# Graph network on one core: layer 2's end, layer 3's table and the output taken bank by bank from PSUM, weights of layer 3 loaded earlier, one register load for two batches in layer 0

## The diff under test

Layer 0's edge sum loads the windows of two batches (32 places of the table) into registers at once, ahead of the first of them, and adds the 13 tiles of a batch without a further load. In layer 2's last round TensorE also adds the bias and X (through the identity) to the accumulator before the edges, forms W2f Wu and W2b Wu, and VectorE forms the biases' share of h Wu; the weights of layer 3 are loaded in the first round. The accumulator of PSUM is one for layers 2 and 3. Layer 3's table stage takes the layer norm's statistics from PSUM with bn_stats, and ScalarE and VectorE write the normed windows bank by bank; TensorE transposes a bank, ScalarE copies it, TensorE makes the products of two windows, VectorE adds the constant and a store takes two windows. stage_directional first makes (1 + eps) X Wu and adds it to the biases' share, and copies the first accumulator out with both engines. stage_output copies, transposes and multiplies bank by bank with the folded weights, and the result is normed and stored bank by bank. After the edge sum the diff also zeroes the layer 0 table of places once at the start, and the layer 2 work array shares memory with the windows of its table.

```diff
+def node_stats(nc, v, step, S, window, six, st, n, own=None):
+    for w in range(NW):
+        last = nc.vector.bn_stats(six[:, w, :], window(w))
+    step(last)
+    total, apart, var, shift = (st[:, k, :] for k in range(4))
+    step(nc.vector.tensor_tensor(total, six[:, :, 1], six[:, :, 4], ALU.add))
+    step(nc.vector.tensor_tensor(apart, six[:, :, 1], six[:, :, 4], ALU.subtract))
+    step(nc.vector.tensor_tensor(var, six[:, :, 2], six[:, :, 5], ALU.add))
+    step(nc.vector.scalar_tensor_tensor(apart, apart, F / 4.0, apart, ALU.mult, ALU.mult))
+    step(nc.vector.tensor_tensor(var, var, apart, ALU.add))
...
+    nc.vector.tensor_scalar(var, var, 1.0 / F, EPS, ALU.mult, ALU.add).then_inc(S["var_made"].sem, 1)
+    v.wait_ge(S["root_made"].sem, S["root_made"].n + n + 1)
+    step(nc.vector.reciprocal(var, var))
...
+    nc.vector.scalar_tensor_tensor(shift, total, -0.5, var, ALU.mult, ALU.mult).then_inc(S["norm_ready"].sem, 1)
+    return var, shift
...
+            wins = None
             def batch(b, h, i):
-                for g, (s, e) in enumerate(GROUPS):
-                    win = some_offsets(pe, K["tab0"][1:2, :], b * BP + s, e - s, (NW - 1) * P)
-                    if g == 0:
-                        need(pe, S["onehot_made"], b + 1)
-                        need(pe, S["rest_made"], b + 1)
-                        need(pe, S["messages_made"], b + 1)
-                    for u in range(s, e):
-                        last = nc.tensor.matmul(acc[:, ds(win[u - s], P)], msg[:, h, u, :], oh[:, h, u, :], start=False,
-                                                stop=True, skip_group_check=True)
+                nonlocal wins
+                if h == 0:
+                    wins = some_offsets(pe, K["tab0"][1:2, :], i * (2 * BP), 2 * BP, (NW - 1) * P)
+                win = wins[h * BP:h * BP + B]
+                need(pe, S["onehot_made"], b + 1)
+                need(pe, S["rest_made"], b + 1)
+                need(pe, S["messages_made"], b + 1)
+                for u in range(B):
+                    last = nc.tensor.matmul(acc[:, ds(win[u], P)], msg[:, h, u, :], oh[:, h, u, :], start=False,
+                                            stop=True, skip_group_check=True)
...
+                if l == 0:
+                    for dst, src in late:
+                        sp.dma_start(dst, src).then_inc(S["late_in"].sem, 16)
+                    sp.wait_ge(S["zeroed"].sem, S["zeroed"].n + 1)
+                    for dst, src in K["wide_loads"]:
+                        sp.dma_start(dst, src).then_inc(S["wide_in"].sem, 16)
...
+                if l == L - 1:
+                    v.wait_ge(S["late_in"].sem, 16 * len(late))
+                    for i in range(2):
+                        nc.vector.tensor_scalar(columns[:, i, :], K["ones"][:, :], K["b2_col"][:, i:i + 1], None, ALU.mult)\
+                            .then_inc(S["columns_made"].sem, 1)
+                    step(nc.vector.tensor_scalar(K["eps"][:, :], K["eps"][:, :], 1.0, None, ALU.add))
+                    nc.vector.tensor_scalar(K["Wu_own"][:, :], K["Wu"][:, :], K["eps"][:, 0:1], None, ALU.mult)\
+                        .then_inc(S["columns_made"].sem, 1)
+                    step(nc.vector.tensor_scalar(K["req_b"][:, :], K["ones"][0:EAD, :], K["req"][:, 0:1], None, ALU.mult))
+                    step(nc.vector.tensor_tensor(K["deg_b"][:, :], K["deg"][:, :], K["deg_f"][:, :], ALU.subtract))
+                    v.wait_ge(S["shares_made"].sem, 1)
+                    own = K["own"]
+                    for w in range(NW):
+                        made = nc.vector.scalar_tensor_tensor(own[:, w, :], bank[:, F:2 * F], K["deg_b"][:, w:w + 1],
+                                                              K["bu"][:, :], ALU.mult, ALU.add)
+                    step(made)
...
-            step(nc.vector.tensor_tensor(X, X, over_w(bias_row[:, :], NW), ALU.add))
-            step(nc.vector.tensor_tensor(X, X, ps[:, 0:ACC].rearrange("p (w f) -> p w f", f=F), ALU.add))
-            layer_norm(nc, v, step, S, X, big[:, :, :], st, 0)
...
+                    if l == L - 1:
+                        rooted = nc.tensor.matmul(ps[:, w * F:(w + 1) * F], K["ident"][:, :], K["X"][:, w, :],
+                                                  start=False, stop=True, skip_group_check=True)
+                if l == L - 1:
+                    pe.wait_ge(S["late_in"].sem, 16 * len(late))
+                    for i in range(2):
+                        made = nc.tensor.transpose(bank[:, i * F:(i + 1) * F], K["W2"][:, i, :], K["ident"][:, :])
+                    made.then_inc(S["w2_turned"].sem, 1)
+                    pe.wait_ge(S["w2_back"].sem, 1)
+                    for i in range(2):
+                        made = nc.tensor.matmul(bank[:, i * F:(i + 1) * F], w2T[:, i * F:(i + 1) * F], K["Wu"][:, :],
+                                                start=True, stop=True)
+                    made.then_inc(S["fold_made"].sem, 1)
+                    pe.wait_ge(S["fold_back"].sem, 1)
+                    pe.wait_ge(S["columns_made"].sem, 3)
+                    for i in range(2):
+                        made = nc.tensor.matmul(bank[:, i * F:(i + 1) * F], columns[:, i, :], K["Wu"][:, :],
+                                                start=True, stop=True)
+                    made.then_inc(S["shares_made"].sem, 1)
...
+        def _(act):
+            root(nc, act, S, st[:, 2, :], 0)
+            act.wait_ge(S["norm_ready"].sem, n0 + 1)
+            for i in NORM_ACT:
+                for w in windows_of(i):
+                    last = nc.scalar.activation(X[:, w, :], ps[:, w * F:(w + 1) * F], ACT.Identity, scale=st[:, 2, w:w + 1],
+                                                bias=st[:, 3, w:w + 1])
+                last.then_inc(S["normed"].sem, 1)
+            for i, (c, e) in enumerate(BANKS):
+                act.wait_ge(S["x_turned"].sem, i + 1)
+                nc.scalar.activation(UT[:, c:e], ps[:, c:e], ACT.Copy).then_inc(S["x_back"].sem, 1)
+        @block.tensor
+        def _(pe):
+            nc.tensor.matmul(ps[:, BANK7:BANK7 + 2 * F], K["req_b"][:, :], K["Wr"][:, :], start=True, stop=True)\
+                .then_inc(S["const_ready"].sem, 1)
+            for i in range(len(BANKS)):
+                mine, name = (NORM_ACT, "normed") if i in NORM_ACT else (NORM_DVE, "normed_v")
+                pe.wait_ge(S[name].sem, mine.index(i) + 1)
+                for w in windows_of(i):
+                    last = nc.tensor.transpose(ps[:, w * P:(w + 1) * P], X[:, w, :], K["ident"][:, :])
+                last.then_inc(S["x_turned"].sem, 1)
+            pe.wait_ge(S["const_made"].sem, 1)
+            for j, ws in enumerate(turns):
+                pe.wait_ge(S["x_back"].sem, max(min(j, 7), ws[-1] // 4 + 1))
+                if j >= 8:
+                    pe.wait_ge(S["t_taken"].sem, j - 7)
+                for k, w in enumerate(ws):
+                    last = nc.tensor.matmul(ps[:, at(j) + k * 2 * F:at(j) + (k + 1) * 2 * F], UT[:, w * P:(w + 1) * P],
+                                            K["W1fb"][:, :], start=True, stop=True)
+                last.then_inc(S["t_made"].sem, 1)
         @block.vector
         def _(v):
             step = Chain(v, S["vector_steps"])
...
             v.wait_ge(S["const_ready"].sem, 1)
-            nc.vector.tensor_tensor(const[:, :], pc[:, 0:2 * F], b1[:, :], ALU.add).then_inc(S["const_made"].sem, 1)
+            nc.vector.tensor_tensor(const[:, :], ps[:, BANK7:BANK7 + 2 * F], K["b1fb"][:, :], ALU.add)\
+                .then_inc(S["const_made"].sem, 1)
+            scale, shift = node_stats(nc, v, step, S, lambda w: ps[:, w * F:(w + 1) * F], six, st, 0)
+            v.wait_ge(S["norm_ready"].sem, n0 + 1)
+            for i in NORM_DVE:
+                for w in windows_of(i):
+                    last = nc.vector.tensor_scalar(X[:, w, :], ps[:, w * F:(w + 1) * F], scale[:, w:w + 1], shift[:, w:w + 1],
+                                                   ALU.mult, ALU.add)
+                last.then_inc(S["normed_v"].sem, 1)
+            v.wait_ge(S["const_made"].sem, 1)
+            for j, ws in enumerate(turns):
+                v.wait_ge(S["t_made"].sem, j + 1)
+                if j >= TR:
+                    v.wait_ge(stored[j % TR].sem, 16 * (j // TR))
+                nc.vector.tensor_tensor(y[:, j % TR, 0:len(ws), :],
+                                        ps[:, at(j):at(j) + len(ws) * 2 * F].rearrange("p (w f) -> p w f", f=2 * F),
+                                        const[:, :].unsqueeze(1).to_broadcast([P, len(ws), 2 * F]), ALU.add)\
+                    .then_inc(S["t_taken"].sem, 1)
...
+            for i, (c, e) in enumerate(BANKS):
+                v.wait_ge(S["base_made"].sem, i + 1)
+                nc.vector.tensor_tensor(K["own_f"][:, c:e], acc[:, c:e], K["own_f"][:, c:e], ALU.add)\
+                    .then_inc(S["base_taken"].sem, 1)
...
```

(146 more changed lines are left out.)

214 lines of the change are left out of this document (75 added, 139 removed), and 2 rows, old and new, of the table SIGNALS.

## The program it belongs to

```python
x = _layernorm(x + L0(x, edges, edge_attr_2))    # edge MLP, batch norm, segment_sum, division by counts
x = _layernorm(x + L1(x, edges))                 # GCN, batch norm
x = _layernorm(x + L2(x, edges, edge_type_8))    # three relational rounds: 8 relations
x = _layernorm(x + L3(x, edges, edge_attr_16))

def _directional_msg(x, src, dst, edge_attr, req, W1, b1, W2, b2, n_nodes):
    m = jnp.concatenate([x[src], edge_attr, req_e], axis=-1)
    h = jax.nn.relu(m @ W1 + b1) @ W2 + b2
    return jax.ops.segment_sum(h, dst, num_segments=n_nodes)
# L3: first half of the edges with W1f, b1f, W2f, b2f; second half with W1b, b1b, W2b, b2b
h = (1.0 + eps) * x_self + h_in + h_out
return jax.nn.relu(h @ Wu + bu)
# L2, one round: mean of x[src] over each (dst, relation), times W[relation], + x @ root + bias
```

## The kernel as it stood

| | us |
|---|---|
| time before, median of 3 (lowest to highest) | 7672.66 (7670.03 to 7673.53) |
| the profiled execution's own time | 7681.53 |
| its span | 7679.8 |
| busy: PE / DVE / ACT / POOL | 4121.9 / 3702.3 / 1044.4 / 4621.7 |
| granted TensorE clock, mean | 0.679 |
| layer 0's edge sum, first to last matmul start (L1601) | 2194.3 to 2528.1 |
| last sums of layer 2, vector's add of them starts (L2057) | 6415.78 |
| next gather stage's vector work starts (L2232) | 6513.89 |
| last accumulator of layer 3, its copy starts (L2261) | 7570.02 |

### One profiled run, no edit

One profiled execution on the slowest core, in us unless ns is written; L12 is line 12 of the kernel. 1 busy time (PEld: TensorE's weight loads), 2 busy tenths in 40 slices (PEclk: granted clock), 3 DMA queues, 4 the chain that ended last, 5 costly groups with the idle time before them and its releaser, 6 DMA issues. The chain is left out here.

```text
span 7679.8 us, 95643 instructions
## 1 busy us (share of the span) xinstructions
PE 4121.9 (54%) x24285; PEld 3515.2 (46%) x24286; DVE 3702.3 (48%) x8367; ACT 1044.4 (14%) x2174; POOL 4621.7 (60%) x4811
## 2 busy tenths in 40 slices
PE   1045835565667688577777832334433334555554
PEld 0023625555555577467666632333333332445453
DVE  8999786666655577734444322222222222233233
ACT  1000002222223433211111100000000001111111
POOL 4777767777720100067777477776677773776771
PEclk6555556666689799766666766666666665777777
DMA  2000003333354100122222322222222221222220
GB/s 69 10 2 2 2 4 103 104 106 107 107 149 156 36 0 0 43 81 52 52 52 52 101 52 52 52 52 63 92 52 52 52 52 43 57 58 53 57 58 25
DMA packets 422876, 443.80 MB, mean 58 GB/s; under 512 B 313978, under 2 KB 330450, under 8 KB 422542
## 3 DMA queue, kind: packets, MB, share of 16 engines
q0 software_dynamic: 152688, 264.85, 13.7%
q1 hardware_dynamic: 261154, 124.92, 6.0%
q10 hardware_dynamic: 8928, 52.83, 1.8%
HBM read 340.09 MB, written 108.53 MB: 58 GB/s over the span
## 5 line engine op out<-in xcount | busy, mean ns | idle before, releaser
L1997 POOL DMA_INDIRECT Y_rows<-scratch_Y,rel_rows x2352 | 2261.8, 962 | 1488.6 <-DMA scratch_Y<-Y_window 772.4
L2114 PE MATMUL acc<-Y_rows,onehot 128*128 x5040 | 980.0, 382 | 1438.7 <-SPq L1947 1352.5
L2114 PEld LDWEIGHTS acc<-Y_rows,onehot 128*128 128x128 f32 x5040 | 945.8, 293 | 1466.8 <-issue 1466.7
L2046 DVE TENSOR_SCALAR onehot<-col,loc,edge_weight 128x128 f32<-128x128 f32 x2520 | 667.2, 367 | 1532.0 <-PE acc L2114 1516.7
L2225 POOL DMA_INDIRECT T_rows<-scratch_T,dir_rows x784 | 755.7, 964 | 340.4 <-issue 246.0
L1343 POOL DMA_INDIRECT Q_rows<-scratch_Q,rows x806 | 764.3, 948 | 267.5 <-issue 222.9
L915 POOL DMA_INDIRECT scratch_rec<-scatter_recs,scatter_rows x782 | 773.3, 989 | 250.3 <-issue 231.4
L1495 PE MATMUL psum_h<-PN,onehotT 128*128 x1612 | 519.1, 463 | 410.4 <-ACT attr_termsT L1450 212.8
L1495 PEld LDWEIGHTS psum_h<-PN,onehotT 128*128 128x128 f32 x1612 | 421.1, 320 | 474.0 <-issue 437.6
L2317 PE MATMUL acc<-w1e_wide,attrT 112*128 112x128 f32 x1568 | 300.7, 348 | 372.8 <-DVE messages L2247 342.8
L2317 PEld LDWEIGHTS acc<-w1e_wide,attrT 112*128 112x128 f32 x1568 | 265.4, 253 | 399.0 <-DVE messages L2247 354.7
(11 more groups left out here) (462 smaller groups left out, 6571.1 us busy)
## 6 DMA issues: line engine op xcount, KB each, us to landing
scratch_c<-c_gamma ACTq DMA_DIRECT2D x62, 832.0 KB
c_in<-scratch_c SPq DMA_DIRECT2D x62, 832.0 KB, 4.5
scratch_Y<-Y_window SPq DMA_DIRECT2D x75, 512.0 KB, 2.6
Y_rows<-scratch_Y,rel_rows POOLq DMA_INDIRECT x2352
slots<-scratch_rec SPq DMA_DIRECT2D x806, 2.0 KB
Q_rows<-scratch_Q,rows POOLq DMA_INDIRECT x806
T_rows<-scratch_T,dir_rows POOLq DMA_INDIRECT x784
scratch_rec<-scatter_recs,scatter_rows POOLq DMA_INDIRECT x782
```

What stands on the lines that cost most here:

```text
L1997: nc.gpsimd.indirect_dma_start(rows[:, to, :], None, table, bass.IndirectOffsetOnAxis(ap=K["rel_rows"][:, t:t + 1], axis=0))\
L2046: made = nc.vector.tensor_scalar(oh[:, h, u, :], K["col"][:, 0:P], loc[:, t], K["weight"][:, t], ALU.is_equal, ALU.mult)
L2114: added = nc.tensor.matmul(ps[:, ds(win[u], P)], oh[:, h, u, :], rows_f[:, ds(at[u], F)], start=False, stop=True, skip_group_check=True)
```

## Timing with the edit

Change in run time: -3.2%.

The changed kernel takes 7424.96 us (median; 7423.22 to 7427.78) against 7673.09 us before: a ratio of 0.9678, 95% interval 0.9661 to 0.9694, 248 us less. The profiled execution has a span of 7421.5 us; the one of before (span 7679.8 us, own time 7681.5 us) was some 8 us above its median, so the two traces differ by 258 us.

A forecast was written before the change was run, and what follows sets the result against it. The span was taken as a row of stages, each with its own limit (TensorE in the edge sum); gains of about 100, 53, 60 and 1.5 us were summed to 214 us, giving 7458 us, range 7425 to 7500.

The forecast's parts named there:

- TensorE set the edge sum through its gaps: Layer 0's edge sum: four groups a batch, each behind about 0.5 us; 5.4 us a batch becomes 3.75, about 100 us gained.
- the loads of c would hold a batch at 4.5 us: Layer 0's edge sum: likelier miss, c's loads (832 KB) set the batch time, giving about 7505 us.
- One gap in two batches: Layer 0's edge sum: 26 passes need 3.2 us; with one gap in two batches about 3.5 us a batch.
- Layer 2's end and the table: Layer 2's last sums to next gather stage: 98 us become 45 (15 statistics, norm, turn; 25 products; 5 end), 53 gained.
- seven vector passes of 3.5 us: Old stretch after layer 2's last sums: seven vector passes over all windows, part of its 98 us.
- The output: Last sums to span's end: 110 us become 50 (30 transposes and products, 12 statistics and norm, 8 stores), 60 gained.
- Work moved into layer 2's last round hides: Layer 2's last round: the added work hides behind gathers, the ring holding seven batches of 17 us.
- The split copy between the halves: Copy of the first accumulator between the two halves, split over two engines: gives 1.5 us.
- strongest case for a slower kernel: 32-register loads cost several us each and 75 added steps delay gathers: over 200 us of stalls, near 7700 us; slower 0.02.

## Looking back

### Why the forecast came out at its lower edge, and which terms were mis-sized

**The main cause.** The kernel became 248 us faster (0.9678, 0.9661 to 0.9694) in three stretches. The largest gain is layer 0's edge sum, where register loads (TensorE reads the places of the windows into registers) stood between groups of matmuls: with only the paired register load put into the kernel before, it took 7571.3 us instead of 7674.8 us, 103.5 us less, and the edge sum fell from 333.8 to 224.4 us. The rest, about 145 us, lies between layer 2's last sums and layer 3's first gather (99.2 us became 30.1 us) and behind the last accumulator (109.8 us became 36.5 us). In the former, the products of layer 3's table went from 62.4 to 11.0 us; with the one-partition matmul for its constant put back alone they took 49 us, so most of that gain is this matmul's going. In the latter no run takes the parts of the gain apart. The forecast of 7458 us was 33 us too high, mainly because the products of layer 3's table (25 us against 11) and the output's transposes and products (30 us against 17) were priced too dear.

**TensorE set the edge sum through its gaps: right.** The forecast read four gaps of about 0.5 us a batch and 3.2 us of passes, and expected 3.75 us a batch after; it was 3.65 us. That this came so close is in part luck: of the 3.75 us, 0.25 us were added for the loads of c, for which no trace shows a delay of that size, and they made up for a register-load gap taken too small (below). That the loads of c would hold a batch at 4.5 us did not come true: the engines that move data were busy 0.69 of the stage at 237 GB/s, and a load of c took 4.5 us to land before and after. But two can be under way, and a batch went through in 3.65 us, and in 3.46 us with one load of 13 registers for each batch.

**"One gap in two batches": right in its number, wrong in its size.** The forecast kept the old gap of 0.5 us, behind three or four registers, for a load of 32. With 32 registers the gap is 1.1 to 1.4 us. One load of 13 registers a batch makes the stage 12.1 us shorter than the pair (214.5 against 226.6 us), and a load of 32 ahead of every batch makes it 38.6 us longer (265.2 us). From 13 to 32 registers a load costs 0.82 us more, about 43 ns a register, as far as it shows in this loop. With 13, VectorE's 3.24 us of work a batch is nearly the limit, so a cheaper load would gain little more. The Trainium skill, "DMA: Bandwidth & Descriptors", section "Latency and other measured facts", gives a floor of about 600 ns for `tensor_load`, taken here to be this kind of load. The old gaps behind three or four registers, near 0.5 us, are close to that, and the gaps of 0.23 and 0.53 us behind 13 registers lie below it, presumably since part of the load passes while matmuls are still running; no run measures a load itself.

**Layer 2's end and the table: mechanism right, one term mis-sized.** Forecast for the new way: 15 us for statistics, norm and turn, 25 us for the products, 5 us for the last store and the stage's end. Measured from the trace: 15.2, 11.0 and 4.0 us. Of the miss of 15 us, 14 us are the products, which were priced at 1.06 us a window from rows at a granted clock of 0.50. The forecast carried that clock over to a stage from which its cause had been taken. The cause is a matmul whose operand had one partition, by which the old stage added the constant to each window: put back into the changed kernel, it took the granted clock from 1.00 to 0.50 after 10 us and the products from 11 to 49 us (7467.8 us in all, one execution), while the same number of matmuls with 128 partitions stayed at 1.00 (7436.4 us, one execution). The 30 us of idle time ahead of the old stage were not the cause: with as much put ahead of the new one, the products ran at 0.97. Already at 1.00 a pair of passes took 0.63 us beside one-partition matmuls instead of 0.43 us. By the Trainium skill, "TensorEngine Tiling (Array Packing)", section "Key Properties", changing the tiling mode drains TensorE. The gap of 0.33 us ahead of each weight load in that run, and none with 128 partitions, fits this, if a one-partition operand changes the mode, which the profile does not show. Why the clock then falls stays open. TensorE was busy throughout, and the busy share of its weight loads does not tell the cases apart: 4.7 of 10 us ahead of the fall, but 4.4 of 10 us at a clock that stayed at 1.00 (layer 2's table products, 512 columns wide, in the changed kernel), and 16.6 of 24 us at 0.50 beside one-partition matmuls that add layer 2's bias. The forecast's reading of the old stage also had a slip: it counted seven vector passes of 3.5 us between the last sums and the weights, and the trace has six. Its total of 98 us is right all the same, since the marks at the two ends give it (99.2 us with the ones used here).

**The output: right in its parts, and mis-sized.** Forecast 50 us: 30 for transposes and products, 12 for statistics and norm, 8 for stores. Measured 36.5 us: 17.2, some 14 with the last bank's two additions, and 5.7. The forecast's 30 us name no clock. In the trace all 17.2 us ran at 1.00 with TensorE busy throughout; at 0.50 the same work would take some 34 us (an estimate, twice as long). TensorE went from the last sums to the first transpose within 0.3 us, where the old stage kept it idle for 10.8 us behind a copy and a load of weights and it was granted 0.68 and then 0.50 until 30 us after the last sums. No run separates how much of the 13 us is the clock and how much the overlap of banks.

**Work moved into layer 2's last round hides: right.** The stretch from the edge sum to layer 2's last matmul did not grow (3887.3 us before, 3884.0 us after), with 50 more matmuls for bias and X, six for folding the weights (the forecast said 75 steps in all) and 50 vector operations in it. TensorE still waits there for gathered rows, 1295 us against 1352 us in the three rounds.

**The split copy between the halves: right, undersized.** From the copy's start to VectorE's first addition of gathered rows in the second half it was 9.9 us and is 7.2 us; 1.5 us were forecast, 2.7 came.

The forecast's strongest case for a slower kernel, a register load so dear and a last round so delayed that 200 us are eaten, was real in one small part: the load of 32 is dear by 12 us, and the last round was not delayed.

### What to carry to other kernels

Where TensorE waits for nothing that the profile shows between short groups of matmuls, count the register loads in the code between them: one load for a whole batch of 13 tiles took 119 us out of a stage of 334 us, but load only the registers that the batch needs, since loading 32 for every two batches gave 12 us of that back. Do not carry a stage's granted clock over to its successor without asking what held it there: a constant added by a matmul of one partition stretched 25 windows by 38 us, where the addition by VectorE took 0.69 us for two windows, beside TensorE's 0.87 us. And look at passes over all windows at 3.5 us each, one behind the other: six of them and the wait for weights put 32 us between layer 2's last sums and the first transpose. With bn_stats (5.0 us), small operations (2 us), weights loaded earlier and a norm that two engines write bank by bank (4.3 us, beside the transposes) it was 11 us. No run separates these parts.

### What the runs showed of the hardware

- A larger register load by TensorE from an SBUF table showed a larger cost: 19 more registers, 0.82 us more for each load (265.2 against 214.5 us in 62 batches).
- One-partition matmuls, one behind each full one, held the granted clock at 0.50 for 39 us in which TensorE was busy 38.9 us; 128 partitions in the same place left it at 1.00. In layer 2's bias rounds the same alternation was granted 0.50 for 24 us (kernel before, second round), and one such matmul behind two full ones left it at 1.00 for 25 us (changed kernel, last round).
- After 30 us without TensorE work, 25 float32 transposes (5.5 us) ran at 0.50; the products behind them were granted 0.97 on average.
